# Cross-attention and mixture of experts: keys centred by a matmul, values projected earlier

## The diff under test

The keys of batches 1 to 3 were centred in two steps: TensorE made their means, and VectorE subtracted these. Now GpSimd makes a matrix, identity minus mean, one matmul with it gives the centred keys, and ScalarE copies them from PSUM between its copy of the transposed probabilities of batch 0 and its sums over the tokens of batch 1. The projection of the values of batches 1 to 3 moves from behind the first up chunk to behind the centring, and 10 of 20 idle matmuls go. The keys of batch 0 are treated as before.

```diff
@@ -114,6 +114,7 @@
             return first_sb[:, J * D:] if b == 0 else ctx_rest[:, (b - 1) * KEYS:b * KEYS]
 
         mean_mat = sb("mean_mat", [P, P])
+        center_mat = sb("center_mat", [P, P])
         warm = sb("warm", [P, P], mybir.dt.bfloat16)
         up_f = sb("up_f", [P, C, P])
         up_hi = sb("up_hi", [P, C, P], f32r)
@@ -173,7 +174,7 @@
 
         up_bank = [(bank_a, up_ps[0], up_ps[1])[g % 3] for g in range(N_CHUNKS)]
 
-        kbar_ps = [up_ps[0], gb_ps[0]]
+        kbar_ps, rest_ps = up_ps[0], gb_ps[0]
         FIRST_KEYS, OTHER_KEYS = slice(0, KEYS), slice(KEYS, B * KEYS)
 
         def tiles(ps, w):
@@ -186,6 +187,7 @@
         mean_ready, warm_ready = sem("mean_ready"), sem("warm_ready")
         const_ready, kbar_done, kc_ready, vproj_done, vproj_ready = map(sem, (
             "const_ready", "kbar_done", "kc_ready", "vproj_done", "vproj_ready"))
+        center_ready, kcrest_done, kcrest_ready = map(sem, ("center_ready", "kcrest_done", "kcrest_ready"))
         uphi_ready, uplo_ready = map(sem, ("uphi_ready", "uplo_ready"))
 
         scores_done, bn1_tiles, mv1_tiles, var1_ready, rs1_ready = map(sem, (
@@ -292,6 +294,9 @@
                                             ALU.subtract).then_inc(uplo_ready, 1)
 
             rstd1(0)
+            pool.wait_ge(ld_weights, 16)
+            pool.wait_ge(mean_ready, 1)
+            nc.gpsimd.tensor_tensor(center_mat[:, :], ident, mean_mat[:, :], ALU.subtract).then_inc(center_ready, 1)
             rstd2(0)
             rstd1_of_squares(1)
             pool.wait_ge(uphi_ready, 1)
@@ -355,6 +360,8 @@
 
             softmax_exp(0)
             copy_probT(0)
+            act.wait_ge(kcrest_done, 1)
+            nc.scalar.copy(kc[:, OTHER_KEYS], rest_ps[:, OTHER_KEYS]).then_inc(kcrest_ready, 1)
             spread_of_tokens(1)
             copy_xnT(0)
             softmax_exp(1)
@@ -526,9 +533,9 @@
                         nc.vector.tensor_tensor(x1[:, b, j, :], sum_ps(b, j), x1[:, b, j, :],
                                                 ALU.add).then_inc(last_ready, 1)
 
-            def center_context(keys, source, done):
-                dve.wait_ge(kbar_done, done)
-                nc.vector.tensor_tensor(kc[:, keys], source, kbar_ps[done - 1][:, keys],
+            def center_first_context():
+                dve.wait_ge(kbar_done, 1)
+                nc.vector.tensor_tensor(kc[:, FIRST_KEYS], context(0), kbar_ps[:, FIRST_KEYS],
                                         ALU.subtract).then_inc(kc_ready, 1)
 
             def values(batches, done):
@@ -539,7 +546,7 @@
                                         ALU.add).then_inc(vproj_ready, 1)
 
             stats1(0, 0)
-            center_context(FIRST_KEYS, context(0), 1)
+            center_first_context()
             stats1(0, 1)
             head_max(0, 0)
             head_bias(0, 0)
@@ -553,7 +560,6 @@
             for i in range(2):
                 attention_out(0, i)
                 stats2(0, i)
-            center_context(OTHER_KEYS, ctx_rest, 2)
             normalize(0, 0)
             normalize(0, 1)
             attention_head(1)
@@ -600,7 +606,7 @@
             def scores(b):
 
                 pe.wait_ge(ld_pair[b - 1] if b else ld_xT0, 16)
-                pe.wait_ge(kc_ready, 2 if b else 1)
+                pe.wait_ge(kcrest_ready if b else kc_ready, 1)
                 if b == 2:
                     pe.wait_ge(vproj_ready, 2)
                 elif b == 3:
@@ -712,9 +718,14 @@
                 for _ in range(n):
                     nc.tensor.matmul(down_ps[:, 0:P], warm[:, :], warm[:, :], start=True, stop=True)
 
-            def key_means(keys, source, ps):
-                nc.tensor.matmul(ps[:, keys], mean_mat[:, :], source, start=True,
+            def first_key_means():
+                nc.tensor.matmul(kbar_ps[:, FIRST_KEYS], mean_mat[:, :], context(0), start=True,
                                  stop=True).then_inc(kbar_done, 1)
+
+            def center_other_keys():
+                pe.wait_ge(center_ready, 1)
+                nc.tensor.matmul(rest_ps[:, OTHER_KEYS], center_mat[:, :], ctx_rest, start=True,
+                                 stop=True).then_inc(kcrest_done, 1)
 
             def project_values(batches, ps):
                 for b in batches:
@@ -726,7 +737,7 @@
             keep_warm(24)
             pe.wait_ge(mean_ready, 1)
             pe.wait_ge(ld_first, 16)
-            key_means(FIRST_KEYS, context(0), kbar_ps[0])
+            first_key_means()
             keep_warm(4)
             scores(0)
             pe.wait_ge(ld_weights, 16)
@@ -739,8 +750,9 @@
             keep_warm(2)
             attend(0, 1)
             pe.wait_ge(ld_rest, 16)
-            key_means(OTHER_KEYS, ctx_rest, kbar_ps[1])
-            keep_warm(20)
+            center_other_keys()
+            project_values(range(1, B), value_ps[1])
+            keep_warm(10)
             transpose_xn(0, 0)
             scores(1)
             logits(0, 0)
@@ -749,7 +761,6 @@
             up_half(0, 0)
             logits(0, 1)
             up(0)
-            project_values(range(1, B), value_ps[1])
             for g in range(N_CHUNKS + LAG):
                 if (b := stage_batch(g, PROBT)) is not None:
                     transpose_prob(b)
```

## The program it belongs to

```python
def _L0_xattn_ref(query, key, value, W_out, b_out):
    scale = 1.0 / jnp.sqrt(jnp.asarray(d, dtype=query.dtype))
    scores = jnp.einsum('bqd,bkd->bqk', query, key) * scale
    attn = jax.nn.softmax(scores, axis=-1)
    ctx = jnp.einsum('bqk,bkd->bqd', attn, value)
    return jnp.einsum('bqd,ed->bqe', ctx, W_out) + b_out

def _L0_ffn_ref(x, shared_up, shared_down, routed_up, routed_down, router_w):
    up_s = jnp.einsum('th,seh->tse', xt, shared_up)
    shared = jnp.einsum('tse,she->th', jax.nn.gelu(up_s, approximate=False), shared_down)
    probs = jax.nn.softmax(xt @ router_w.T, axis=-1)
    topk_p, topk_i = jax.lax.top_k(probs, TOP_K)
    gate = jnp.zeros_like(probs).at[jnp.arange(xt.shape[0])[:, None], topk_i].add(topk_p)
    up_r = jnp.einsum('th,reh->tre', xt, routed_up)
    act = jax.nn.gelu(up_r, approximate=False) * gate[:, :, None]
    routed = jnp.einsum('tre,rhe->th', act, routed_down)

x = x + _L0_xattn_ref(_layernorm(x, axis=-1), ctx_1024, ctx_1024, L0_xattn_W_out, L0_xattn_b_out)
x = x + _L0_ffn_ref(_layernorm(x, axis=-1), L0_ffn_shared_up, L0_ffn_shared_down, L0_ffn_routed_up, L0_ffn_routed_down, L0_ffn_router_w)
```

## Where the time went without the edit

| | before |
|---|---|
| time, median of 3 runs | 95.52 us (92.47 to 95.82) |
| profiled execution, its own time | 92.31 us |
| its span in the profile | 90.4 us |
| TensorE (PE) busy | 84.6 us, 94% of the span |
| VectorE (DVE) busy | 59.0 us, 65% |
| ScalarE (ACT) busy | 46.6 us, 52% |
| GpSimd (POOL) busy | 14.5 us, 16% |
| chain that ended last: PE / DVE / DMA | 83% / 7% / 3% |

### One profiled run, no edit

The page is one execution under the profiler, slowest core; times in us unless marked ns, Lnnn a source line. Parts: engine busy times, 40 slices in busy tenths (PEclk is TensorE's granted clock), DMA queues, the critical chain, the costliest instruction groups (busy, mean ns, idle before and its releaser), DMA issues.

```text
span 90.4 us, 1730 instructions
## 1 busy us (share of the span) xinstructions
PE 84.6 (94%) x603; PEld 73.2 (81%) x603; DVE 59.0 (65%) x229; ACT 46.6 (52%) x106; POOL 14.5 (16%) x32
## 2 busy tenths in 40 slices
PE   5986879999999999999999999999999999999990
PEld 5874867577678799997899999978999999799980
DVE  0375974984879996888599836888885533834130
ACT  5035947994438888224338995233389434243000
POOL 3070381008714000315000000050000000000000
DMA  2989920000000000000300000003000000300003
GB/s 45 331 322 400 411 99 9 4 0 0 0 0 0 0 11 0 0 0 0 116 0 7 4 0 0 0 0 116 0 7 0 0 0 0 116 0 0 7 0 116
DMA packets 2168, 4.80 MB, mean 53 GB/s; under 512 B 240, under 2 KB 880, under 8 KB 2160
## 3 DMA queue, kind: packets, MB, share of 16 engines
q1 hardware_dynamic: 2016, 4.62, 14.0%
q10 hardware_dynamic: 144, 0.07, 0.3%
HBM read 3.64 MB, written 1.05 MB: 52 GB/s over the span
## 4 chain that ended last, share of the span: by engine, by line
PE 83%; DVE 7%; DMA 3%; issue 1%; ACT 1%
PE down L702 29%; PE up L680 6%; PE up L687 4%; PE up L689 4%; PE up L688 4%; PE bank_c L632 4%; PE bank_b L648 4%; DMA first_sb<-first_dram 3%; PE bank_b L640 3%; PE gb L610 3%; PE bank_c L702 3%; PE bank_a L687 2%; DVE x L521 2%; PE bank_a L689 2%; PE bank_a L688 2%; PE bank_b L702 2%
## 5 line engine op out<-in xcount | busy, mean ns | idle before, releaser
L702 PEld LDWEIGHTS down<-down_f,gated_r 128*128 128x128 f32 x208 | 27.6, 191 | 3.2 <-issue 1.2
L702 PE MATMUL down<-down_f,gated_r 128*128 128x128 f32 x208 | 28.4, 274 | 0.0
L582 DVE TENSOR_TENSOR gated_r<-act_r,gb 128x512 f32<-128x512 f32 x32 | 21.6, 679 | 10.2 <-ACT act_r L386 9.7
L386 ACT ACTIVATE act_r<-up 128x512 f32<-128x512 f32 x24 | 14.4, 600 | 15.8 <-PE up L689 13.7
L386 ACT ACTIVATE act_r<-bank_a 128x512 f32<-128x512 f32 x12 | 7.2, 599 | 8.2 <-PE bank_a L689 7.0
L687 PE MATMUL up<-xn_hi,up_hi 128*128 128x512 f32 x18 | 8.6, 477 | 0.0
L267 POOL TENSOR_TENSOR rs<-var,mhalf 128x4 f32<-128x4 f32 (+1 forms) x9 | 7.9, 875 | 0.8
L264 POOL TENSOR_SCALAR var<-mv 128x4 f32<-128x4 f32 (+1 forms) x9 | 1.7, 194 | 37.8 <-DVE mv L402 37.7
L689 PE MATMUL up<-xn_hi,up_lo 128*128 128x512 f32 x18 | 7.1, 395 | 0.0
L688 PE MATMUL up<-xn_lo,up_hi 128*128 128x512 f32 x18 | 7.1, 393 | 0.0
L713 PE MATMUL down<-warm 128*128 128x128 bf16 x58 | 5.5, 258 | 1.1 <-POOL warm L254 1.1
(11 more groups left out here) (115 smaller groups left out, 148.8 us busy)
## 6 DMA issues: line engine op xcount, KB each, us to landing
pair_sb<-pairs_dram SPq DMA_DIRECT2D x3, 512.0 KB, 8.0
out_dram<-x SPq DMA_DIRECT2D x3, 256.0 KB, 2.0
up_f<-upT_dram SPq DMA_DIRECT2D x1, 576.0 KB, 7.2
down_f<-downT_dram SPq DMA_DIRECT2D x1, 576.0 KB, 8.9
first_sb<-first_dram SPq DMA_DIRECT2D x1, 294.5 KB, 3.0
xT_sb<-xT_dram SPq DMA_DIRECT2D x1, 256.0 KB, 3.3
weights_sb<-weights_dram SPq DMA_DIRECT2D x1, 192.0 KB, 3.3
out_dram<-x SPq DMA_DIRECT2D x1, 128.0 KB, 1.8
```

What stands on the lines that cost most here:

```text
L386: nc.scalar.activation(act_r[:, g % N_ACT, :], up_bank[g][:, :], ACT.Gelu).then_inc(act_chunks, 1)
L582: nc.vector.tensor_tensor(gated_r[:, r % N_GATED, :], act_r[:, g % N_ACT, :], gb_ps[g // C % 2][:, :], ALU.mult).then_inc(gated_chunks, 1)
L702: mm = nc.tensor.matmul(sum_ps(b, j), source(g)[:, j * P:(j + 1) * P], down_f[:, c, :], start=c == 0 and (b == B - 1 or j == 0), stop=c == ...
```

## A guess before measuring

The prediction took TensorE, busy for 94% of the span, to bound the kernel. For the gates' transposes, 0.6 to 0.7 us late, it added 0.5 us to the time before and forecast 96.0 us, from 92.6 to 96.7 us.

## Measured

Change in run time: +3.6%.

| | before | changed |
|---|---|---|
| time, median of 4 runs each | 94.0 us (92.44 to 95.82) | 95.93 us (95.64 to 95.99) |
| changed over before, the executions compared | | 1.0364 (95%: 1.0334 to 1.0393) |
| profiled execution, its own time | 92.31 us | 95.88 us |
| its span | 90.4 us | 94.0 us |
| TensorE busy | 84.6 us | 89.1 us |

So the comparison says 3.6% slower. One thing is needed to read it: both kernels have executions from 92.0 to 93.2 us and others from 95.5 to 96.3 us, with nothing between, and all four runs of the changed kernel here were of the upper group, while the ratio takes those of the kernel before from the lower one.

The account below looks back on a forecast made before the run.

Parts of the forecast that it names:

- The times before lie between 92.47 and 95.82 us, so the range must hold both ends: For the whole kernel's time: the spread of earlier times was to be covered by a range from 92.6 to 96.7 us.
- within 2%: Whole kernel: changed time less than 2% away from the time before, chance 0.65; faster by more 0.17, slower by more 0.18.
- ScalarE's queue: Prologue: the centred keys' copy delays ScalarE's sums, so its copy of the transposed tokens starts 0.94 us late.
- The gates, not the projection, set the start of the dense stretch: End of prologue: gates hang on the router's chain, so their transposes start 0.6 to 0.7 us late despite 0.66 us saved.
- TensorE is dense behind the gates and keeps the delay: Behind the gates' transposes: TensorE's matmuls run almost without a break, so the delay stays; 0.5 us added.
- The strongest rival, 94.6 us, hidden by waits: Prologue: waits hide ScalarE's delay, 0.66 us and part of 0.36 us are won, kernel 0.9 us faster; no own chance given.

Follow-up runs that it names:

- Run 14: Not a label but "Run 14 times more": the changed kernel unaltered, repeated; eight executions at 92.78 to 93.22 us, six at 95.60 to 96.31 us.

## Looking back

### Why the prediction got the cost about right and the verdict wrong

The measured outcome, 1.0364, has one main cause, and it is not the edit: TensorE ran the prologue at 1.2 GHz in the executions of the changed kernel and at 2.4 GHz in those of the kernel before that they were compared with. In the traced execution of the changed kernel (95.88 us) it stayed at 1.2 GHz to about 16 us; in the traced one of the kernel before (92.31 us) it had 2.4 GHz from about 4 us. Ten idle matmuls of 128 columns took 1.27 us of the timeline in the first, and twenty of them 1.28 us in the second. Run 14 times more, the changed kernel took 92.78 to 93.22 us in eight executions; against the quick executions of the kernel before, 92.04 to 92.71 us, that is 1.0059 (1.0038 to 1.008). Its six others and the seven of the kernel before near 96 us, the upper groups, both average 95.96 us. That the clock rose late in the untraced executions near 96 us too is inferred from their times; none of the kernel before was traced.

- **The step that failed: "The times before lie between 92.47 and 95.82 us, so the range must hold both ends".** The prediction took 3.4 us of spread as scatter to be covered, and did not ask what it was. It was two levels of TensorE in the prologue, 3.4 us apart, and the sum has no term for them. A cost of 0.5 us, read from a trace of a 92.31 us execution, was added to a median of 95.52 us that mixed the two groups, and "within 2%" was given 0.65 with no thought that four runs could all fall on one side. The forecast was thus half a percent of loss where the comparison gave 3.6%, of which the levels make all but about 0.6%. That 96.0 us lay so near the measured 95.93 us is luck: it is owed to this mixture and not to the sum.
- **ScalarE's queue as the cost of about 0.5 us.** The sums over the tokens of batch 1 were to wait for the centring matmul and its copy, make the copy of the transposed tokens late, and with it logits, router and gates. The quick executions are some 0.5 us slower, as the sum had it, but no quick execution was traced, so its terms are not sized one by one. The queue is there in every trace of the changed kernel: in the 95.88 us one ScalarE waits 2.15 us for the centring, copies from 13.19 us, ends its sums near 16.2 us and starts the copy of the tokens right there. Whether it costs anything hangs on TensorE. At 1.2 GHz it did not: the copy ended at 16.50 us, TensorE's scores of batch 1 only at 17.15 us, and the upper groups of both kernels average the same. With 1 instead of 24 idle matmuls ahead of the data the clock rose before the scores, and there the logits waited 0.36 us for ScalarE. The working has three slips that do not change the outcome. The 0.5 us was set below the 0.6 to 0.7 us that it had worked out for the transposes of the gates, without a reason. From 10.8 us, 2.81 us of sums end near 13.6 and not 13.55 us, so the copy is 0.98 us late and not 0.94. And it passed over that in the kernel before the logits waited for the scores, not for the copy: from the start of the copy to the gates it needed 4.82 us, where the changed kernel with ScalarE as the last wait needed 20.95 - 16.32 = 4.63 us. An estimate from these rows: 0.98 less 0.19 us makes the gates 0.8 us late. Their transposes followed 0.92 us behind the start of the gates before and 0.75 us where they waited for the gates, and less these 0.17 us some 0.6 us are left, near the measured 0.5.
- **The gates, not the projection, set the start of the dense stretch.** The prediction first booked 0.66 us for the moved projection, then overruled it since the gates hang on the router's chain. That was right: with the projection moved alone, in place of ten idle matmuls, quick against quick, the time stayed (1.0013, 0.9988 to 1.0037), and TensorE waited 0.32 us for the gates.
- **TensorE is dense behind the gates and keeps the delay.** It is: from the writing of the gates to the end 73.0 us before, 72.9 us after.
- **The strongest rival, 94.6 us, hidden by waits, did not come.** It too was reckoned from the mixed median; quick against quick the kernel lost about 0.5 us and gained nothing.

The rival reason for the 3.4 us, the change's own waits, falls by three comparisons. With 56 instead of 24 idle matmuls ahead of the data the changed kernel took 95.49 us and the kernel before 95.08 us, 0.4 us apart, where waits of its own would have put the changed one some 3.4 us higher. With 1 instead of 24 they took 95.53 and 95.21 us, 0.3 us apart. And the changed kernel, only repeated, fell into both groups, which alone rules out a fixed cost of 3.4 us.

Why an execution rises early or late is not shown. The matmuls up to the first changed one, past 9 us, are the same in both kernels, and the level has parted by 4 us, so the edit cannot have set it through what TensorE did. The Trainium skill, "TensorE: Matmul & The Clock Gate", section "What's actually happening", says that the array stays at half rate until activity releases it. The traces agree in the two levels (1.27 and 0.72 us of the timeline for ten matmuls of 128 columns). The same section of the Trainium skill says that the gate goes by its own rhythm, which does not restart with a kernel, and that the point of the rise therefore varies by 500 ns either way. The measurement decides here: the rises at about 4 and about 16 us are some 12 us apart, so a spread of that size does not make the two groups, and the rhythm itself no run shows.

Open: whether the change also makes the late rise more frequent. Over all runs the upper group came in 10 of 18 executions of the changed kernel and in 11 of 35 of the kernel before, which is too few to say; in the kernel with the projection moved alone it was 6 of 10. That the first four executions were all of the upper group is put down to chance. With 6 of 14, the share of the later runs, and independent executions, four of four come about three times in a hundred (an estimate), so the chance was a rare one or the share was higher then.

### What to carry to other kernels

If the times of one kernel lie in two groups, find out what parts them before comparing anything with it: take one matmul of fixed size from either trace and compare its duration, ahead of the first changed instruction too. Compare group with group, over enough executions that both kernels show both groups. And work that is taken off the chain of waits is only worth what the next wait leaves of it: here 0.66 us of projection stood in a wait for the gates, and its removal gave nothing.

### What the runs showed of the hardware that was not expected

- The rise of TensorE's clock came at about 4 us in the trace of the kernel before and at about 16 us in that of the changed kernel, in executions whose TensorE work began alike. The executions of the kernel before near 96 us cost it about 3.6 us of 92.4 (means 95.96 and 92.40 us). In the late trace of the changed kernel TensorE was busy 4.00 us of the 4 us from 4 to 8 us and 3.27 us of those from 8 to 12 us, and the rise still came only about 16 us.
- The column of the granted clock read 1.00 over a stretch in which the same ten matmuls took 1.07 us of the chain, as in one that it gave as 0.51. Durations of equal matmuls are the safer sign.
- The clock also fell in mid-prologue: with 56 idle matmuls ahead of the data it was given as 1.00 from 8 to 12 us, when the products of batch 0 took 0.68 us as at 2.4 GHz, then as 0.51 from 12.4 to 15.6 us, after 4 us in which TensorE had been busy for 2.86 us. It came back while TensorE was busy without a break (3.20 of 3.20 us).
